# Exp on the transposed shifted scores, from PSUM to SBUF, with the four engines' programs in a new order

**Profile.** The page is one execution under the profiler, slowest core; times in us unless marked ns, Lnnn a source line. Parts: engine busy times, 40 slices in busy tenths (PEclk is TensorE's granted clock), DMA queues, the critical chain, the costliest instruction groups (busy, mean ns, idle before and its releaser), DMA issues.

```text
span 87.4 us, 2019 instructions; the slowest of 8 cores (85.4 to 87.4 us)
## 1 busy us (share of the span) xinstructions
PE 75.0 (86%) x662; PEld 56.0 (64%) x662; DVE 69.7 (80%) x224; ACT 59.5 (68%) x158; POOL 49.2 (56%) x75
## 2 busy tenths in 40 slices
PE   4963999999989689678989699988999999999930
PEld 3722956656645476533555467657899998999720
DVE  3029757795989997999999889972699999998970
ACT  2422475489899668593759848889979984778500
POOL 7346999960207949646992896052497269500230
PEclk9997557999999999999999999999999999999997
DMA  0899980000000000000000000000000000011002
GB/s 10 265 198 282 319 253 6 0 0 8 0 4 4 0 0 8 0 0 4 0 0 0 0 8 0 0 0 8 0 0 0 4 4 8 0 31 29 0 0 60
DMA packets 4346, 3.30 MB, mean 38 GB/s; under 512 B 616, under 2 KB 4080, under 8 KB 4336
## 3 DMA queue, kind: packets, MB, share of 16 engines
q1 hardware_dynamic: 4048, 3.04, 12.3%
q10 hardware_dynamic: 288, 0.13, 0.6%
HBM read 2.91 MB, written 0.26 MB: 36 GB/s over the span
## 4 chain that ended last, share of the span: by engine, by line
PE 46%; DVE 26%; POOL 8%; issue 6%; DMA 5%; ACT 4%; POOLq 1%; DVEq 0%; ACTq 0%
PE score_bank L411 10%; PE score_bank L774 7%; DMA x_all<-in_x 5%; DVE xn L185 4%; DVE neg_max L415 4%; DVE shifted L423 4%; PE e_bank L317 3%; PE c_bank L730 3%; POOL attend_rstd L181 3%; DVE xf L185 2%; PE e_bank L730 2%; DVE k_act L570 2%; PE c_bank L732 2%; PE e_bank L731 2%; PE c_bank L731 2%
## 5 line engine op out<-in xcount | busy, mean ns | idle before, releaser
L411 PE MATMUL score_bank<-k_bd,q_stat 128*128 128x512 f32 x32 | 18.3, 655 | 0.3 <-DVE shifted L423 0.3
L308 POOL TENSOR_TENSOR k_bd<-k_swap,first_sb 128x512 f32<-128x512 f32 x15 | 15.4, 1048 | 2.4 <-ACT k_swap L297 2.4
L415 DVE TENSOR_REDUCE neg_max<-score_bank 128x8 f32<-128x512 f32 x16 | 10.9, 683 | 2.4 <-PE score_bank L411 2.2
L431 ACT ACTIVATE probs<-shifted 128x512 f32<-128x512 f32 x16 | 9.9, 631 | 2.1 <-DVE shifted L423 2.0
L423 DVE TENSOR_TENSOR shifted<-score_bank,neg_max 128x512 f32<-128x512 f32 x16 | 11.0, 685 | 0.3
L439 PE MATMUL turn_bank<-ident,probs 128*128 128x128 f32 x64 | 9.7, 278 | 0.5 <-ACT probs L431 0.2
L439 PEld LDWEIGHTS turn_bank<-ident,probs 128*128 128x128 f32 x64 | 7.2, 141 | 3.7 <-ACT probs L431 2.3
L447 ACT COPY probs_t<-turn_bank 128x512 f32<-128x512 f32 x16 | 9.0, 592 | 0.8 <-PE turn_bank L439 0.8
L774 PE MATMUL score_bank<-w_down,act_e 128*128 128x128 f32 x64 | 9.1, 277 | 0.4 <-DVE x_all L815 0.3
L774 PEld LDWEIGHTS score_bank<-w_down,act_e 128*128 128x128 f32 x64 | 8.0, 191 | 0.7 <-issue 0.7
L185 DVE TENSOR_SCALAR xn<-x_all,attend_moments,attend_rstd 128x128 f32<-128x128 f32 x8 | 6.0, 756 | 2.1 <-POOL attend_rstd L181 2.0
(11 more groups left out here) (161 smaller groups left out, 206.4 us busy)
## 6 DMA issues: line engine op xcount, KB each, us to landing
w_gate_up<-in_gate_up SPq DMA_DIRECT2D x1, 1024.0 KB, 8.6
w_down<-in_down SPq DMA_DIRECT2D x1, 512.0 KB, 7.4
w_sq<-in_squares SPq DMA_DIRECT2D x1, 448.0 KB, 6.4
ctx_sb<-in_ctx_t SPq DMA_DIRECT2D x1, 256.0 KB, 3.9
out<-x_all SPq DMA_DIRECT2D x2, 128.0 KB, 1.8
first_sb<-in_first SPq DMA_DIRECT2D x1, 196.0 KB, 4.0
x_all<-in_x SPq DMA_DIRECT2D x1, 192.0 KB, 4.9
x_all<-in_x ACTq DMA_DIRECT2D x1, 64.0 KB, 4.2
```

The source lines that it names most:

```text
L308: engine.tensor_tensor(k_bd[i][:, s], k_swap[l][:, t, s, :].unsqueeze(1).to_broadcast([P, HALF, SEQ]), mask.unsqueeze(2).to_broadcast([P, ...
L411: pe.matmul(score_banks[s][:], q_stat[i % 2][:, 2 * s:2 * s + 2, :], k_bd[i][:, s], start=True, stop=True).then_inc(scores_ready, 1)
L415: dve.tensor_reduce(neg_max[:, i, s * HALF:(s + 1) * HALF], score_banks[s][:].rearrange("p (h k) -> p h k", k=SEQ), AX.X, ALU.max, negate= ...
L431: act.activation(probs[i % 2][:, s], shifted[i % 2][:, s], ACT.Exp, scale=SCALE).then_inc(probs_ready, 1)
```

**Old kernel.**

| | before |
|---|---|
| median of 3 runs | 89.01 us (88.99 to 89.07) |
| the profiled execution, its time | 89.14 us |
| its span on the slowest core (core 1) | 87.4 us |
| spans of the eight cores | 85.4 to 87.4 us |
| PE busy | 75.0 us, 86% |
| DVE busy | 69.7 us, 80% |
| ACT busy | 59.5 us, 68% |
| POOL busy | 49.2 us, 56% |
| PE, DVE, POOL, ACT on the chain that ended last | 46%, 26%, 8%, 4% |
| mean granted TensorE clock, core 1 | 0.954 (others 0.994 to 1.000) |

**Task.**

```python
x = x + _L0_xattn_ref(_layernorm(x), ctx, ctx, Wq, Wk, Wv)       # 16 heads of width 8, 64 keys per sequence
x = x + _L0_ffn_ref(_layernorm(x), W_r, W_k, W_v, mu_r, mu_k)    # token shift, squared relu, sigmoid gate
x = x + _L1_xattn_ref(_layernorm(x), ctx, ctx, Wq, bq, Wk, bk, Wv, bv, Wo, bo)
x = x + _L1_ffn_ref(_layernorm(x), ...)                          # 8 experts, the best 2 of them weighted

# inside each attention:
logits = einsum('bhqd,bhkd->bhqk', q, k) * scale
attn = softmax(logits, axis=-1)
out = einsum('bhqk,bhkd->bhqd', attn, v)
```

**Patch.** The buffer `probs` is gone. TensorE transposes the shifted scores themselves (`turn_shifted` in place of `turn_probs`), and ScalarE applies Exp while it moves the transposed block from PSUM to `probs_t`; `copy_probs` is gone. A `shifted` buffer is now free when its transposes have been done, and a transpose bank when Exp has read it. The programs of TensorE, ScalarE, GpSimd and VectorE are ordered anew from start to end with the same other operations; the first parts of three of them are shown. Later in ScalarE's program the four `split_hi`, which stood together after the mix of tile 1, are spread from run 1 to run 6, and in VectorE's `set_biases` stands about 15 operations later.

```diff
--- before.py
+++ after.py
@@ -119,7 +119,6 @@
         q_stat = [sb(f"q_stat{j}", [P, 4, SEQ]) for j in (0, 1)]
         neg_max = sb("neg_max", [P, RUNS, HEADS])
         shifted = [sb(f"shifted{j}", [P, 2, HALF * SEQ]) for j in (0, 1)]
-        probs = [sb(f"probs{j}", [P, 2, HALF * SEQ]) for j in (0, 1)]
         probs_t = [sb(f"probs_t{j}", [P, HALF, P]) for j in (0, 1)]
         mixed_t = [sb(f"mixed_t{j}", [P, 2, P]) for j in (0, 1)]
         inv_sum = sb("inv_sum", [P, RUNS, HALF, 2])
@@ -330,7 +329,7 @@
 
         xt_ready, xt_copied, q_ready, q_copied = (sem(n) for n in ("xt_ready", "xt_copied", "q_ready", "q_copied"))
         scores_ready, max_done, shifted_ready, probs_ready = (sem(n) for n in ("scores_ready", "max_done", "shifted_ready", "probs_ready"))
-        probs_turned, turned_copied = sem("probs_turned"), sem("turned_copied")
+        shifted_turned = sem("shifted_turned")
         mixed_ready, mixed_copied, o_ready = sem("mixed_ready"), sem("mixed_copied"), sem("o_ready")
         inv_done, attn_ready = sem("inv_done"), sem("attn_ready")
         attended = [sem(f"attended{l}") for l in range(LAYERS)]
@@ -419,39 +418,32 @@
             dve.wait_ge(max_done, 2 * i + s + 1)
             if i >= 2:
 
-                dve.wait_ge(probs_ready, 2 * (i - 2) + s + 1)
+                dve.wait_ge(shifted_turned, 2 * (i - 2) + s + 1)
             dve.tensor_tensor(shifted[i % 2][:, s].rearrange("p (h k) -> p h k", k=SEQ), score_banks[s][:].rearrange("p (h k) -> p h k", k=SEQ),
                               neg_max[:, i, s * HALF:(s + 1) * HALF].unsqueeze(2).to_broadcast([P, HALF, SEQ]), ALU.add).then_inc(shifted_ready, 1)
 
+        def turn_shifted(pe, i, s):
+            pe.wait_ge(shifted_ready, 2 * i + s + 1)
+            if i:
+
+                pe.wait_ge(probs_ready, 2 * (i - 1) + s + 1)
+            for n in range(PAIRS):
+                mm = pe.transpose(turn_banks[s][:, n * P:(n + 1) * P], shifted[i % 2][:, s, n * P:(n + 1) * P], ident[:])
+            mm.then_inc(shifted_turned, 1)
+
         def exponentiate(act, i, s):
-            act.wait_ge(shifted_ready, 2 * i + s + 1)
+            act.wait_ge(shifted_turned, 2 * i + s + 1)
             if i >= 2:
 
-                act.wait_ge(probs_turned, 2 * (i - 2) + s + 1)
-            act.activation(probs[i % 2][:, s], shifted[i % 2][:, s], ACT.Exp, scale=SCALE).then_inc(probs_ready, 1)
-
-        def turn_probs(pe, i, s):
-            pe.wait_ge(probs_ready, 2 * i + s + 1)
-            if i:
-
-                pe.wait_ge(turned_copied, 2 * (i - 1) + s + 1)
-            for n in range(PAIRS):
-                mm = pe.transpose(turn_banks[s][:, n * P:(n + 1) * P], probs[i % 2][:, s, n * P:(n + 1) * P], ident[:])
-            mm.then_inc(probs_turned, 1)
-
-        def copy_probs(act, i, s):
-            act.wait_ge(probs_turned, 2 * i + s + 1)
-            if i >= 2:
-
                 act.wait_ge(mixed_ready, i - 1)
-            act.copy(probs_t[i % 2][:, s * PAIRS:(s + 1) * PAIRS, :],
-                     turn_banks[s][:].rearrange("p (n t) -> p n t", t=P)).then_inc(turned_copied, 1)
+            act.activation(probs_t[i % 2][:, s * PAIRS:(s + 1) * PAIRS, :],
+                           turn_banks[s][:].rearrange("p (n t) -> p n t", t=P), ACT.Exp, scale=SCALE).then_inc(probs_ready, 1)
 
         def mix_values(pe, i):
 
 
             l, t = RUN_AT[i]
-            pe.wait_ge(turned_copied, 2 * (i + 1))
+            pe.wait_ge(probs_ready, 2 * (i + 1))
             if t == 0:
                 pe.wait_ge(v_placed, 4 * (l + 1))
...
@@ -850,95 +842,95 @@
             def _(pe):
                 warm_up(pe)
                 project_keys(pe, 0)
+                project_values(pe, 0)
                 project_keys(pe, 1)
                 turn_tokens(pe, 0)
                 project_queries(pe, 0)
-                project_values(pe, 0)
+                project_keys(pe, 2)
+                scores(pe, 0, 0)
                 turn_tokens(pe, 1)
-                scores(pe, 0, 0)
+                scores(pe, 0, 1)
                 project_queries(pe, 1)
-                scores(pe, 0, 1)
                 project_values(pe, 1)
+                turn_shifted(pe, 0, 0)
+                scores(pe, 1, 0)
+                turn_shifted(pe, 0, 1)
                 turn_tokens(pe, 2)
-                scores(pe, 1, 0)
-                turn_probs(pe, 0, 0)
+                scores(pe, 1, 1)
+                mix_values(pe, 0)
                 project_queries(pe, 2)
-                scores(pe, 1, 1)
-                turn_probs(pe, 0, 1)
+                turn_shifted(pe, 1, 0)
+                turn_mixed(pe, 0)
                 scores(pe, 2, 0)
-                turn_probs(pe, 1, 0)
-                mix_values(pe, 0)
+                turn_shifted(pe, 1, 1)
                 turn_tokens(pe, 3)
                 scores(pe, 2, 1)
-                turn_mixed(pe, 0)
-                turn_probs(pe, 1, 1)
+                mix_values(pe, 1)
                 project_queries(pe, 3)
-                project_keys(pe, 2)
...
@@ -987,82 +979,66 @@
                 act.dma_start(ident[:], identity).then_inc(ident_loaded, 16)
                 load_exp(act)
                 copy_keys(act, 0)
+                copy_keys(act, 1)
                 copy_tokens(act, 0)
-                copy_keys(act, 1)
                 copy_queries(act, 0)
+                place_values(act, 0)
                 copy_tokens(act, 1)
-                place_values(act, 0)
                 copy_queries(act, 1)
+                copy_keys(act, 2)
                 exponentiate(act, 0, 0)
+                exponentiate(act, 0, 1)
                 copy_tokens(act, 2)
-                exponentiate(act, 0, 1)
+                copy_mixed(act, 0)
                 copy_queries(act, 2)
-                copy_probs(act, 0, 0)
                 exponentiate(act, 1, 0)
-                copy_probs(act, 0, 1)
+                place_values(act, 1)
                 exponentiate(act, 1, 1)
-                copy_mixed(act, 0)
                 copy_tokens(act, 3)
-                copy_probs(act, 1, 0)
+                split_hi(act, 0)
+                copy_mixed(act, 1)
+                copy_queries(act, 3)
+                copy_mix(act, 0)
                 exponentiate(act, 2, 0)
-                copy_probs(act, 1, 1)
-                copy_queries(act, 3)
-                place_values(act, 1)
-                copy_mixed(act, 1)
-                copy_keys(act, 2)
+                activate_mix(act, 0)
+                split_hi(act, 1)
                 exponentiate(act, 2, 1)
-                copy_mix(act, 0)
-                copy_probs(act, 2, 0)
-                copy_probs(act, 2, 1)
-                activate_mix(act, 0)
+                copy_mix(act, 1)
+                copy_mixed(act, 2)
                 exponentiate(act, 3, 0)
-                copy_mixed(act, 2)
...
@@ -1096,48 +1072,48 @@
             @block.gpsimd
             def _(pool):
                 zero_values(pool, 0)
+                zero_values(pool, 1)
+                build_keys(pool, 0, 1, k_first_built)
                 attend_factor(pool, 0)
-                build_keys(pool, 0, 1, k_first_built)
+                build_keys(pool, 1, 0, k_built)
                 attend_factor(pool, 1)
                 attend_factor(pool, 2)
-                build_keys(pool, 1, 0, k_built)
-                attend_factor(pool, 3)
                 build_keys(pool, 1, 1, k_built)
                 build_keys(pool, 2, 0, k_built)
+                attend_factor(pool, 3)
                 build_keys(pool, 2, 1, k_built)
                 build_keys(pool, 3, 0, k_built)
                 build_keys(pool, 3, 1, k_built)
-                zero_values(pool, 1)
                 mix_factor(pool, 0)
+                split_lo(pool, 0)
                 build_keys(pool, 4, 0, k_built)
+                build_keys(pool, 4, 1, k_built)
                 mix_factor(pool, 1)
...
```

More of the change, by code:

```diff
@@ L874, in _ @@
-                turn_probs(pe, 1, 1)
+                mix_values(pe, 1)
                 project_queries(pe, 3)
-                project_keys(pe, 2)
-                mix_values(pe, 1)
+                turn_mix(pe, 0)
+                turn_mixed(pe, 1)
+                turn_shifted(pe, 2, 0)
                 scores(pe, 3, 0)
-                turn_mixed(pe, 1)
-                turn_probs(pe, 2, 0)
-                turn_mix(pe, 0)
+                project_mix(pe, 0)
+                turn_shifted(pe, 2, 1)
@@ L882, in _ @@
                 scores(pe, 3, 1)
-                turn_probs(pe, 2, 1)
-                project_mix(pe, 0)
+                mix_kv(pe, 0)
+                turn_mix(pe, 1)
                 mix_values(pe, 2)
-                turn_mix(pe, 1)
-                mix_kv(pe, 0)
+                turn_shifted(pe, 3, 0)
+                project_mix(pe, 1)
                 turn_mixed(pe, 2)
-                turn_probs(pe, 3, 0)
-                turn_probs(pe, 3, 1)
-                project_mix(pe, 1)
+                turn_shifted(pe, 3, 1)
```

(175 more changed lines are left out.)

78 lines of the change are left out of this document (33 added, 45 removed).

**Effect.** The edit cost 6.1% of the run time.

| | before | after |
|---|---|---|
| median of 4 runs | 89.0 us (88.88 to 89.07) | 95.02 us (94.12 to 95.69) |
| the profiled execution, its time | 89.14 us | 94.5 us |
| its span on the slowest core | 87.4 us | 92.7 us |
| spans of the eight cores | 85.4 to 87.4 us | 88.4 to 92.7 us |

The ratio is 1.061, with a 95% interval of 1.056 to 1.066; in microseconds that is 5.4. The medians are of all four runs, while the ratio leaves out slow ones, like the profiled execution of the changed kernel, in which the cores of one die ran about 1.5% longer than the other's at a slightly lower TensorE clock; it rests on runs of 94.1 to 94.8 us.

A forecast was written before the change was run, and what follows sets the result against it. No engine alone was taken to bound 16 to 60 us (VectorE limits the middle, ScalarE and TensorE the first stretch); TensorE is full from 60 us. 89.0 - 1.2 - 1.0 + 0.5 = 87.3 us, range 85.6 to 89.2.

The forecast's parts named there:

- ScalarE sheds 9 to 10 us of work: Half runs on ScalarE: 16 Exps (631 ns) and 16 copies (592 ns) become 16 Exps reading PSUM; 9 to 10 us go.
- The shorter handover gives 1.2 us at fill and drain: Shift to value mixing, one ScalarE link sooner: some 0.6 us once at fill, once before the last stage; about 1.2 us.
- Moving the second layer's keys ahead takes ScalarE's backlog off the chain, 1 us: ScalarE around 23 to 27 us: second layer's key copies move ahead off the chain; perhaps 1 us gained.
- Work ahead of the first score costs 0.5 us: Before the first score: values and second layer's keys projected earlier, values up to 1.71 us, partly filling TensorE's wait; 0.5 us lost.
- The rival named in the prediction: Start: moved work delays VectorE by the full 1.7 us, later stretches cannot catch up; about 90.0 us, slower given 0.17.
- The middle stretch gives nothing, and the experts are unchanged: Middle stretch limited by VectorE (15.03 of 16 us), no gain; from 60 us TensorE is full with the same matmuls.

The follow-up runs named there:

- run 7: Not a follow-up run: one of the kernel's eight attention runs, attended at 61.7 us before (core 4) and 63.7 us after (core 7).

**Why the prediction was wrong.**

The forecast was 87.3 us, faster; the kernel took 95.02 us, slower by 6.1% in the ratio, which is 5.4 us. The main cause is the new order of the first stretch, each engine's program up to about the second score: with that stretch put back in all four programs and all else of the change kept, the kernel took 90.43 us, 1.2% over the kernel before instead of 6.1%, so 4.3 of the 5.4 us go. Its root at the start is GpSimd's program. Giving the old kernel nothing but GpSimd's new first stretch made it 93.06 us (4.2 us slower), and moving one operation there, the factor of the first layer norm behind the first key block, made it 91.08 us (2.3 us). In the changed kernel, GpSimd's first stretch put back alone brought VectorE's first row maximum from 13.6 to 16.6 us back to 10.7 to 13.2, as before the change. The time was then still 92.99 us (ratio 1.042). In the profiled execution its two slowest cores had TensorE at 1.2 GHz for two stretches of 3.4 us, while its full-clock cores, those with no such stretch ahead of the last matmuls, were as fast as with all four programs put back.

- **"ScalarE sheds 9 to 10 us of work": right for the two passes, less in all.** Exp from SBUF and the copy took 18.9 us, the fused Exp takes 9.4 us at 599 ns each. ScalarE's busy time in all fell by 7.6 us, from 59.5 to 51.9 us.
- **"The shorter handover gives 1.2 us at fill and drain": fell.** With the fused Exp in the old order the kernel took 89.23 us, ratio 1.002 (0.999 to 1.006), and from the first maximum to the first attended run (VectorE's first `attn`) it took 9.3 us as before. At the fill the chain went over VectorE, with a normalisation of 2.70 us that stood beside GpSimd's work, and ScalarE only waited longer. The new order does use the shorter handover: there the same way took 7.1 us. But that is 2.2 us back out of a start that was 2.7 to 3.7 us late, and the later order lost it again.
- **"Moving the second layer's keys ahead takes ScalarE's backlog off the chain, 1 us": not borne out in the time.** The kernel with the old first stretches, its keys late again, and the new later order was the faster one (90.43 against 95.02 us). On full-clock cores it took 71.6 to 72.0 us from the first maximum to the last matmul, and with only GpSimd's first stretch put back, keys early, 71.4 and 71.9. The move was not timed alone.
- **"Work ahead of the first score costs 0.5 us": the step that failed.** It priced the matmuls moved ahead on TensorE and never followed GpSimd's list. The matmuls cost nothing that shows: with them still ahead of the first score and GpSimd's order put back, the first maximum was as early as before. With GpSimd's new order it came 2.7 us later on a full-clock core (11.3 to 14.0 us) and 3.7 us later on the slowest core of each kernel (12.9 to 16.6 us). The reason: the layer norm's factor waited for the first key block, and this for a matmul and a copy behind the load of the first weights. The rival named in the prediction, a late start that is not caught up, was the right kind of way to lose, but it too put the delay on the moved matmuls, with 1.7 us, so its 90.0 us was too low as well.
- **"The middle stretch gives nothing, and the experts are unchanged": too kind.** On full-clock cores the way from the first attended run to the last took 42.6 us instead of 41.1, and from there to the last matmul 21.8 instead of 20.8. About 1.2% stays when only the later order and the fused Exp are new. Bias scaling and a normalisation that each took a microsecond beside GpSimd's key blocks are one part: moving four weight operations ahead took 1.0 us off the way to run 7 on a full-clock core, though the whole kernel's gain (90.43 to 89.67 us) is within the overlap of the intervals. At the first expert units a GpSimd operation of 1.24 us was on the chain; with it moved, the load of the Silu table, 1.28 us, was on it instead, and that was not taken away.
- **TensorE's clock in the middle was not in the sum at all.** The slowest core of the changed kernel had one stretch of 3.4 us at 1.2 GHz from about 34 us on, and from run 1 to run 2 took 9.9 us where a core with the full clock took 8.4: 1.5 us. Such a stretch between 28 and 48 us appears in the profiled executions of all four kernels with the new later order (on 4, 6, 1 and 3 of the 8 cores) and in none of the four with the old one. Just ahead of each of these 16 stretches TensorE had waited twice for VectorE, either 1.28 and 0.50 us or some 0.93 to 1.06 and 0.94 us, and in the kernels with the old order no wait of TensorE between 28 and 48 us is longer than 0.81 us. The two waits on core 6 of the changed kernel:

```profile
32.38 0.49 PE L567 MATMUL e_bank<-w_sq,k_act 128*128 128x128 f32 x2 [1.28 <-DVE k_act L562]
33.37 0.33 PE L534 MATMUL d_bank<-ident,xf 128*128 128x128 f32 x1 [0.50 <-DVE xf L184]
```

With all four first stretches put back, the first pair is a single wait of 1.24 us, and no core lost its clock there. But core 7 of the changed kernel had the same two waits as core 6 and kept its clock. That these waits bring the clock down is argued from this and not shown.

For the slowest cores the loss adds up: first maximum 3.7 us later, first maximum to first attended run 2.2 us shorter, first to last attended run 3.0 us longer (about 1.4 of it the clock), the rest 0.9 us longer, together 5.4 us; the span grew by 5.3 us.

**What to carry to other kernels.**

When a change rewrites the order of several engines, find in each new program the first operation that a critical chain needs, and read what now stands ahead of it and what that waits for: one step of 0.75 us, the layer norm's factor, moved behind a key block that waits for a load, cost 2.3 us, and from the first attended run on nothing caught it up (41.0 to 41.1 us to the last one, as before). Time the local change in the old order first; here that one run said that the fused Exp was worth nothing by itself. An engine with idle time (GpSimd, busy 56% of the span) can still set the start, and work taken off an engine that waited anyway, as ScalarE here, only made its waits longer. Compare cores with the full clock with each other before the slowest ones: two kernels 2.6 us apart (92.99 and 90.43 us) were alike on their full-clock cores.

**What the runs showed of the hardware.**

- In these traces VectorE's `tensor_scalar` operations from SBUF to SBUF stretched beside GpSimd's tensor work: the two mix-weight products took 2.12 us instead of 0.47, an 8-column bias scaling 1.02 us where its neighbour took 0.16. The products ended at 14.05 us and GpSimd's two key blocks at 13.97. Operations with a PSUM input kept their length: in the changed kernel the maximum ran in 0.68 us (start at 15.29 on core 7) while GpSimd built key blocks from 14.71 to 17.75. (A maximum that stands right behind a stretched operation can show a longer record, as it begins before that one ends.) The Trainium skill, page "GPSIMD Engine Reference", section 1 (Specifications), says that GpSimd's SBUF interfaces are shared with VectorE, with contention for VectorE instructions in a 2-port mode or with two SBUF inputs. The traces agree in that the stretched operations read here all have their tensor input in SBUF; they have only one, and no trace shows which mode they ran in.
- The stretch can cover two GpSimd operations in a row: a normalisation of 0.34 us took 2.70 us on the chain of the kernel with the fused Exp in the old order, and 2.80 us in the kernel before, core 4, where GpSimd built key blocks until 16.2 us and then filled the second layer's value blocks until 18.0. The normalisation ended at 18.1.
- Exp from PSUM over 128x512 took 598 to 599 ns, Exp from SBUF 631 and the plain copy from PSUM 592, so here the function cost 7 ns on the way out of PSUM.
